# A decoder layer on one chip: convolution weights in two transfers, ScalarE's detour two units later, pieces made by GpSimd

## The edit

The convolution's weights are loaded in two transfers of 128 output channels each, the second behind the second half of x. TensorE projects the gate branch of the first half right behind its input projection, convolves the first half in two steps, and transposes the second half of x only then; the projection of the second half moves behind the first step sizes. ScalarE loads the silu table at the start and applies the silu to the first gate branch directly; its detour lies in unit 4, not 2, and takes the projection's 96 rows to SBUF at once. The second half's projections on TensorE move from units 0 and 1 to 2 and 3. GpSimd makes the pieces of B and C for the second half from that copy, and the mask's pieces, both of which VectorE made. The hunk that only names semaphores is left out.

```diff
@@ -166,7 +166,10 @@
         xsT = sb("xsT", [P, HV, TAPS - 1 + T])
         zT = sb("zT", [P, HALVES, HV, TH])
         uT = sb("uT", [P, HALVES, HV, TH])
-        dt_raw = sb("dt_raw", [DTR, HALVES, TH])
+        dt_raw = sb("dt_raw", [DTR, TH])
+        dbc_sb = sb("dbc_sb", [96, TH])
+        bc_rest = sb("bc_rest", [64, TH])
+        dt_rows = [dt_raw[:], dbc_sb[0:DTR, :]]
         bc_parts = sb("bc_parts", [96, HALVES, TH], BF16)
         soft = sb("soft", [P, 3, HALVES, HV, TH])
         e_dt, log_dt, r_dt = (soft[:, i] for i in range(3))
@@ -282,7 +285,7 @@
             return (2, 4)[hf]
 
         def z_bank(hf):
-            return (1, 3)[hf]
+            return 3
 
         def conv_bank(hf, g):
             return ((6, 7), (7, 7))[hf][g]
@@ -358,9 +361,10 @@
             sp.dma_start(x[:, 0], halves_in(0)).then_inc(ld["x0"], 16)
             sp.dma_start(const[:, 0:CONST_FIRST], cc[:, 0:CONST_FIRST]).then_inc(ld["x0"], 16)
             sp.dma_start(w_in[:], a["L0_attn_W_in"]).then_inc(ld["win"], 16)
-            sp.dma_start(conv_k[:], a["L0_attn_conv_k"].rearrange("k i o -> i k o")).then_inc(ld["conv"], 16)
+            sp.dma_start(conv_k[:, :, 0:P], a["L0_attn_conv_k"].rearrange("k i o -> i k o")[:, :, 0:P]).then_inc(ld["conv"], 16)
             sp.dma_start(small[:], a["small"]).then_inc(ld["conv"], 16)
             sp.dma_start(x[:, 1], halves_in(1)).then_inc(ld["x1"], 16)
+            sp.dma_start(conv_k[:, :, P:DI], a["L0_attn_conv_k"].rearrange("k i o -> i k o")[:, :, P:DI]).then_inc(ld["conv1"], 16)
             sp.dma_start(w_x[:], a["L0_attn_W_x"].rearrange("(h p) n -> p h n", p=P)).then_inc(ld["small"], 16)
             sp.dma_start(w_dt[:], a["L0_attn_W_dt"]).then_inc(ld["small"], 16)
             sp.dma_start(const[:, CONST_FIRST:CONST_SECOND], cc[:, CONST_FIRST:CONST_SECOND]).then_inc(ld["masks"], 16)
@@ -443,8 +447,11 @@
                 if hf:
 
                     pe.wait_ge(s["u_ready"], HV * HALVES)
+                else:
+
+                    pe.wait_ge(s["z_ready"], 1)
                 for h in range(HV):
-                    mm = pe.matmul(ps[:, dt_bank(hf, h), TH * hf * h:TH * hf * h + TH], w_dt[:, P * h:P * h + P], dt_raw[:, hf, :],
+                    mm = pe.matmul(ps[:, dt_bank(hf, h), TH * hf * h:TH * hf * h + TH], w_dt[:, P * h:P * h + P], dt_rows[hf],
                                    start=True, stop=True)
                     if h == HV - 1 or not hf:
 
@@ -470,16 +477,18 @@
                           stop=True).then_inc(s["simss_psum"], 1)
 
             pe.wait_ge(s["warm_ready"], 1)
-            warm_up(26)
+            warm_up(32)
             x_transposes_in(0)
             warm_up(8)
             pe.wait_ge(ld["win"], 16)
             project_in(0, 0, xs_bank(0), "xs_psum0")
-            x_transposes_in(1)
+            project_in(0, 1, z_bank(0), "z_psum")
             pe.wait_ge(ld["conv"], 32)
             pe.wait_ge(s["fills_ready"], 5)
-            convolve(0)
-            project_in(1, 0, xs_bank(1), "xs_psum0")
+            convolve(0, [0])
+            pe.wait_ge(ld["conv1"], 16)
+            convolve(0, [1])
+            x_transposes_in(1)
             pe.wait_ge(ld["small"], 32)
             project_dbc(0)
             gate_columns()
@@ -573,15 +582,13 @@
             UNITS = HALVES * PAIRS
             pe.wait_ge(s["sel_ready"], 1)
 
-            project_in(0, 1, z_bank(0), "z_psum")
+            project_in(1, 0, xs_bank(1), "xs_psum0")
             spread_b(0)
             spread_c(0)
+            spread_b(1)
 
             pe.wait_ge(s["e_ready"], HV)
             project_in(1, 1, z_bank(1), "z_psum")
-
-            pe.wait_ge(s["z_ready"], 1)
-            spread_b(1)
             context_t()
             convolve(1, [0])
             context_kv()
@@ -597,9 +604,9 @@
                     spread_values()
                 if u in (1, 2):
                     skip_term(0, u - 1)
-                if u == 0:
+                if u == 2:
                     project_dbc(1)
-                if u == 1:
+                if u == 3:
                     project_dt(1)
                 if u in (PAIRS + 3, PAIRS + 4):
                     skip_term(1, u - PAIRS - 3)
@@ -948,7 +955,7 @@
             def take_dt(hf):
 
                 dve.wait_ge(s["dbc_psum"], hf + 1)
-                dve.tensor_copy(dt_raw[:, hf, :], ps[0:DTR, dbc_bank(hf), 0:TH]).then_inc(s["dtraw_ready"], 1)
+                dve.tensor_copy(dt_raw[:], ps[0:DTR, dbc_bank(hf), 0:TH]).then_inc(s["dtraw_ready"], 1)
 
             def take_bc(hf):
 
@@ -977,7 +984,7 @@
 
                 if hf:
                     dve.wait_ge(s["logsum_ready"], 1)
-                    dve.wait_ge(s["bc_ready"], HALVES)
+                    dve.wait_ge(s["dtraw_ready"], HALVES)
                     step = bank(DELTA).rearrange("p (h t) -> p h t", h=HV)
                     dve.tensor_scalar(step, log_dt[:, 1], DT_MIN, DT_MAX, ALU.max, ALU.min).then_inc(s["delta_psum"], 1)
                     dve.wait_ge(s["delta_psum"], 1)
@@ -993,20 +1000,13 @@
 
             x_take(0)
             conv_input(0)
-            x_take(1)
             dve.wait_ge(ld["conv"], 32)
             dve.tensor_tensor(sim_sq[:], sim, sim, ALU.mult).then_inc(s["simsq_ready"], 1)
             for h in range(HV):
                 dve.tensor_scalar(diag_d[:, h, :], ident, skip_d[:, h:h + 1], None, ALU.mult).then_inc(s["diag_ready"], 1)
             dve.wait_ge(ld["masks"], 32)
             dve.tensor_copy(sel32[:], cst("sel32", 96).unsqueeze(2).to_broadcast([96, 32, P])).then_inc(s["sel_ready"], 1)
-            link(dve.tensor_copy(mask_f[:], mask_i[:]))
-            link(dve.tensor_scalar(mask_f[:], mask_f[:], -1.0, NEG, ALU.add, ALU.mult))
-            link(dve.tensor_copy(mask_small[0:1], mask_f[:]))
-            link(dve.tensor_tensor(mask_rest[32:33], mask_f[:], mask_small[0:1], ALU.subtract))
-            link(dve.tensor_copy(mask_small[32:33], mask_rest[32:33]))
-            dve.tensor_tensor(mask_small[64:65], mask_rest[32:33], mask_small[32:33],
-                              ALU.subtract).then_inc(s["masksmall_ready"], 1)
+            x_take(1)
             take_dt(0)
             take_bc(0)
             dve.wait_ge(s["simss_psum"], 1)
@@ -1060,7 +1060,7 @@
 
             def gated(hf):
                 dve.wait_ge(s["sum_done"], PAIRS * (hf + 1))
-                dve.wait_ge(s["silu_ready"], hf + 1)
+                dve.wait_ge(s["z_ready"], 1 + 2 * hf)
                 if hf:
 
                     dve.wait_ge(s["wout_psum"], 1)
@@ -1129,10 +1129,8 @@
             for u in range(UNITS):
                 scan_input(u)
                 scan(u)
-                if u == 3:
+                if u == 4:
                     cap(1)
-                if u == 4:
-                    take_bc(1)
                 if u == 6:
                     step_sizes(1)
                 if u == PAIRS + 2:
@@ -1355,14 +1353,10 @@
         @block.scalar
         def _(act):
 
-            def z_take(hf):
+            def gate_branch(hf):
                 act.wait_ge(s["z_psum"], hf + 1)
-                act.activation(zT[:, hf].rearrange("p h t -> p (h t)"), bank(z_bank(hf)), ACT.Copy).then_inc(s["z_ready"], 1)
-
-            def gate_branch(hf):
-                act.wait_ge(s["z_ready"], hf + 1)
-                z = zT[:, hf].rearrange("p h t -> p (h t)")
-                act.activation(z, z, ACT.Silu).then_inc(s["silu_ready"], 1)
+                act.activation(zT[:, hf].rearrange("p h t -> p (h t)"), bank(z_bank(hf)),
+                               ACT.Copy if hf else ACT.Silu).then_inc(s["z_ready"], 1)
 
             def conv_out(hf, g):
                 act.wait_ge(s["conv_psum"], HV * hf + g + 1)
@@ -1380,6 +1374,8 @@
                 act.wait_ge(s["ecap_ready"], hf + 1)
                 act.activation(log_dt[:, hf], e_dt[:, hf], ACT.Ln, bias=1.0).then_inc(s["log_ready"], 1)
 
+            act.preload_act_table_set("silu_and_others")
+            gate_branch(0)
             act.wait_ge(ld["conv"], 32)
             conv_out(0, 0)
             conv_out(0, 1)
@@ -1387,12 +1383,10 @@
             act.activation(exp_a[:], a_log, ACT.Exp).then_inc(s["expa_ready"], 1)
             act.wait_ge(s["expa_ready"], 1)
             act.activation(neg_a[:], exp_a[:], ACT.Copy, scale=-1.0).then_inc(s["nega_ready"], 1)
+            dt_exp(0)
+            dt_log(0)
             act.wait_ge(s["xs_psum0"], HALVES)
             act.activation(xsT[:, :, TAPS - 1 + TH:TAPS - 1 + 2 * TH], halves_of(xs_bank(1)), ACT.Copy).then_inc(s["xs_ready"], 1)
-            dt_exp(0)
-            z_take(0)
-            dt_log(0)
-            z_take(1)
             act.activation(gate_s[:], gates_in, ACT.Exp, scale=-1.0).then_inc(s["gexpneg_ready"], 1)
             act.wait_ge(s["ctxT_psum"], 1)
             act.activation(ctxT[:], ps[:, CTX, 0:S2], ACT.Copy).then_inc(s["ctxT_ready"], 1)
@@ -1401,16 +1395,18 @@
                 act.wait_ge(s["kv_psum"], 1)
```

(65 more changed lines are left out.)

## The computation

```python
xz = x @ W_in
xs, res = jnp.split(xz, 2, axis=-1)
xc = conv(xs, conv_k, 4 causal taps, 2 groups) + conv_b
u = silu(xc)
dbc = u @ W_x                       # 64 columns for dt, 16 for B, 16 for C
delta = clip(softplus(dbc[..., :64] @ W_dt + b_dt), DT_MIN, DT_MAX)
dA = exp(delta[..., None] * A);  dBu = delta[..., None] * u[..., None] * B[:, :, None, :]
h_t = dA_t * h_(t-1) + dBu_t;    y_t = sum over n of h_t * C_t
out = (y + u * D) * silu(res) @ W_out
```

## Baseline

| what | before |
|---|---|
| time, median of 3 runs (range) | 175.38 us (174.84 to 175.6) |
| profiled execution, its time | 176.04 us |
| its slowest core's span | 174.3 us |
| busy: TensorE, VectorE, ScalarE, GpSimd | 129.5, 121.8, 73.8, 68.2 us |
| share of the chain that ended last: VectorE, TensorE, issue, ScalarE | 35%, 30%, 12%, 10% |
| first scan starts, last scan starts | 25.59 us, 91.80 us |

### Profiler output for the unedited kernel

How to read it: one execution, slowest core, us unless ns; L and a number is a source line. 1 busy time by engine, 2 the same in 40 slices (tenths; PEclk the granted TensorE clock), 3 DMA queues, 4 the chain that set the end, 5 groups by cost and what they waited for, 6 DMA issues and landing times.

```text
span 174.3 us, 2327 instructions; the slowest of 8 cores (170.0 to 174.3 us)
## 1 busy us (share of the span) xinstructions
PE 129.5 (74%) x793; PEld 83.9 (48%) x799; DVE 121.8 (70%) x222; ACT 73.8 (42%) x165; POOL 68.2 (39%) x65
## 2 busy tenths in 40 slices
PE   6449992699755776587767777769679979999960
PEld 6348681335222222254322364447357958876640
DVE  0239799939999998999999990995562666025373
ACT  0005889788851965555511245355302022160310
POOL 1027205996929466653865110062051630000331
PEclk9978999569999789999999999999956999999996
DMA  2998970000000000000000000000000000000000
GB/s 48 266 260 230 246 190 5 0 0 2 2 0 0 0 0 0 0 0 4 2 0 0 0 4 0 0 2 4 0 0 6 0 0 0 4 0 0 0 0 17
DMA packets 9518, 5.62 MB, mean 32 GB/s; under 512 B 840, under 2 KB 9173, under 8 KB 9506
## 3 DMA queue, kind: packets, MB, share of 16 engines
q1 hardware_dynamic: 9506, 5.47, 12.2%
HBM read 5.40 MB, written 0.07 MB: 31 GB/s over the span
## 4 chain that ended last, share of the span: by engine, by line
DVE 35%; PE 30%; issue 12%; ACT 10%; POOL 5%; DMA 4%; SPq 1%; DVEq 1%; POOLq 0%; ACTq 0%
DVE states L1056 13%; DVE ps L1030 7%; DMA x<-in_x 4%; PE ps L787 4%; PE ps L797 3%; PE ps L428 3%; ACT decay L1427 3%; PE ps L677 2%; PE ps L778 2%; PE ps L438 2%; PE ps L649 2%; POOL soft L1638 1%; DVE xs_max L1152 1%; PE ps L891 1%; PE ps L523 1%
## 5 line engine op out<-in xcount | busy, mean ns | idle before, releaser
L523 PE MATMUL ps<-prod,const 128*128 128x512 f32 x60 | 32.2, 663 | 3.2 <-POOL prod L1638 3.1
L1638 POOL TENSOR_TENSOR prod<-states,c_rep 128x1024 f32<-128x1024 f32 x10 | 23.7, 2371 | 17.1 <-DVE states L1056 15.4
L1056 DVE TENSOR_TENSOR_SCAN states<-decay,ps 128x1024 f32<-128x1024 f32 x11 | 25.1, 2286 | 4.0 <-ACT carry L1439 2.8
L1649 POOL TENSOR_TENSOR rstd<-var_eps,minus_half 128x2 f32<-128x2 f32 (+1 forms) x6 | 3.9, 654 | 52.3 <-DVE var_eps L1089 52.3
L1030 DVE TENSOR_TENSOR ps<-du,ps 128x1024 f32<-128x1024 f32 x16 | 19.6, 1227 | 1.0
L1427 ACT ACTIVATE decay<-delta,neg_a 128x255 f32<-128x255 f32 x44 | 18.6, 497 | 0.6 <-DVE delta L990 0.6
L523 PEld LDWEIGHTS ps<-prod,const 128*128 128x128 f32 x60 | 11.3, 204 | 14.3 <-issue 9.5
L497 PE MATMUL ps<-bc_parts,sel 96*128 96x256 bf16 x32 | 6.5, 288 | 13.9 <-DVE ps L1030 13.9
L1638 POOL TENSOR_TENSOR prod<-states,late 128x1024 f32<-128x1024 f32 x5 | 11.7, 2349 | 8.6 <-DVE states L1056 8.5
L497 PEld LDWEIGHTS ps<-bc_parts,sel 96*128 96x128 bf16 x32 | 2.6, 100 | 24.8 <-issue 24.4
L1056 DVE TENSOR_TENSOR_SCAN states<-late,ps 128x1024 f32<-128x1024 f32 x5 | 11.4, 2286 | 0.7 <-DVE ps L1038 0.6
(11 more groups left out here) (243 smaller groups left out, 264.5 us busy)
## 6 DMA issues: line engine op xcount, KB each, us to landing
w<-in_L_ffn_w SPq DMA_DIRECT2D x2, 512.0 KB, 8.6
conv_k<-in_L_attn_conv_k SPq DMA_DIRECT2D x1, 512.0 KB, 5.5
w_k<-in_L_ffn_k_proj SPq DMA_DIRECT2D x1, 512.0 KB, 6.9
w_v<-in_L_ffn_v_proj SPq DMA_DIRECT2D x1, 512.0 KB, 8.2
w_q<-in_L_ffn_q_proj SPq DMA_DIRECT2D x1, 512.0 KB, 9.1
w_o<-in_L_ffn_o_proj SPq DMA_DIRECT2D x1, 512.0 KB, 8.7
const<-in_consts SPq DMA_DIRECT2D x1, 258.0 KB, 5.9
x<-in_x SPq DMA_DIRECT2D x2, 128.0 KB, 5.0
```

Of the source, the lines that this page charges most:

```text
L523: mm = pe.matmul(bank(y_bank(hf)), ident, products_of[u][:, HV * i:HV * (i + 1), :], start=(m == 0 and i == 0), stop=(m == PAIRS - 1 and i ...
L1056: dve.tensor_tensor_scan(states[:, u % 2].rearrange("p q t -> p (q t)"), decay[u % 3].rearrange("p q t -> p (q t)"), d_bu.rearrange("p q t ...
L1638: pool.tensor_tensor(products_of[u].rearrange("p (n h) t -> p n h t", n=2), states[:, u % 2].rearrange("p (n h) t -> p n h t", n=2), c_rep ...
```

## Timing with the edit

Slower: a run takes 4.1% more time than it did.

The changed kernel took 182.8 us (median of 6 executions, 181.22 to 183.92) against 175.68 us before: a ratio of 1.0412, interval [1.0344, 1.0481].

A forecast was written before the change was run, and what follows sets the result against it. Loads, first convolution and VectorE were taken to bound the path to the first scan, then VectorE to the sixteenth, about 3.65 us a unit. 175.38 - 2.7 (start) + 0.8 (middle) = about 173.4 us, range 171.4 to 175.3.

The forecast's parts named there:

- Behind scan 5, at 48.98 before, I expect the same distances.: From scan 5 to the kernel's end: all later distances stay as before, so nothing is gained or lost there.
- the prediction's way to the other side: Weights hardly sooner; TensorE adds states at half clock, holding scan 5 two us longer: 176.4 us; slower given 0.12.
- The start: Up to the first scan: sooner weights, moved transposes, table load and less idle TensorE take 2.7 us off.
- The weights' term: Before the first convolution: its first half waits for 0.25 MB less, so the weights come 1.5 us sooner.
- The middle: Scan 2 to scan 5: about 5.9 us lost in three units in place of 5.1, giving back 0.8 us.
- The chain: Detour from near 35.0: silus, projection, states, spreads, step projection, exp, then VectorE's cap and product; scan 5 starts near 47.
- The sum: Whole kernel: 175.38 - 2.7 + 0.8 = about 173.4 us; faster by over 0.5% given 0.70.

## Review

### Why the prediction was right or wrong

The prediction was 173.4 us, faster; the measured 182.8 us was slower by 4%.

**The main cause.** In all six executions behind 182.8 us some cores, 28 of 48 in all, ran at a mean granted TensorE clock of 0.79 to 0.82; in the one profiled the clock fell to 0.81 near 11 us and stayed there nearly to the end. On the profiled slowest core the part behind the last scan, in which TensorE sets the pace, took 90.26 us at a mean clock of 0.78; before it was 82.45 at 0.94. That is 7.81 us, and the span is 7.47 us longer. The chain that ended last lies on TensorE for 66 us of those 90. A core of the same execution that kept its clock needed 79.20 us for that part and 168.3 us in all, 13.4 us less with the same instructions. The kernel before is as slow when its clock falls: the two of its executions in which that came took 183.2 and 184.89 us.

**The step that failed** is "Behind scan 5, at 48.98 before, I expect the same distances." It held up to the last scan (42.69 us from scan 5 to it, against 42.82) and failed behind it, where 90.26 us came in place of 82.45. The prediction named the half clock only, as a local cost in the middle; a clock that falls early and stays down for the rest was in no term and not in the range, whose upper end was 175.3. That local cost came too, and it is not tied to the fall. In the profiled execution of the result, in a later one of the same kernel and in one with the start put back, scans 2 to 5 take 16.70 to 17.09 us on the cores on which TensorE adds the states at full clock and 17.35 to 17.62 where it does so at half clock (17.39 on one core at 0.81): well under the two us that the prediction's way to the other side gave it. Where TensorE is at half clock just ahead of ScalarE's detour as well, they take 19.02 to 19.66: three of the eight cores of the result, and one core at a mean clock of 0.93 with the start put back.

**The start**, forecast at 2.7 us off the first scan, came out larger. With the clock held, in a later set of executions, the slowest core has its first scan at 22.00 in place of 25.59, 3.59 us sooner; by the medians of the eight cores it is 3.10. The convolution began 2.43 us sooner on the slowest core (9.00 against 11.43), and took 3.69 in place of 5.00 us, since TensorE had not fallen to half clock ahead of it (1.00 from 12 to 14 us, 0.50 before). The weights' term was too large: forecast to come 1.5 us sooner, the first transfer landed 0.5 us sooner behind its issue (5.0 against 5.5, medians of the cores), and the small constants that the convolution waits for with it 1.05 us sooner (5.4 against 6.45). What TensorE stood idle for in the kernel before was the second half of x; on the slowest core the weights had landed some 3 us ahead of it. The prediction also left out the mask's pieces: with the new start alone put on the kernel before they held VectorE, on one core until 17.80 us, and no gain was left (175.74 us beside 175.9).

**The middle** was forecast to lose 0.8 us and lost 1.29 on the slowest core, 17.37 us from scan 2 to scan 5 in place of 16.08; the medians of the cores differ by 1.14. The chain was as told in the main: VectorE waits 5.29 us for ScalarE's `exp`, which it has to cap, and scan 5 starts at 46.68, forecast near 47. With the start put back as it was, the median of the cores is again 1.28 above before's and the kernel takes 1.0072 of before's time [1.0045, 1.01], so this part of the change is a loss that the earlier start pays for.

**The sum**, while the clock holds, is 172.95 us in one later set (0.9823 of before, [0.9797, 0.985]) and 173.94 in another (0.9849, [0.9806, 0.9893]), on either side of the forecast 173.4 (its terms add to 173.48). That it comes so near is in part luck: on the slowest core the start gave 0.89 us more than forecast and the middle took 0.49 more.

**What stays open** is what makes the clock fall. No part of the change alone accounts for it: with the new start alone put on the kernel before, the clock fell in 2 of 10 executions; with the start put back in the changed kernel in 3 of 8; with TensorE's idle stretch in the kernel before filled by seven multiplications in 3 of 11; in the kernel before in 2 of 59. In the changed kernel it fell in 6 of 6, then 1 of 5, then 0 of 7. With its first convolution held back, by 1.6 us on the core looked at, until all its weights and the second half of x had landed, it fell in 18 of 26, on two chips, 10 of 14 of them beside the changed kernel's 0 of 7. A shift as small as that can change the odds. In the two traces that show a fall it came within the first convolution or within 1.5 us behind its end. The chip or the hour seems to play in as well, and no run says which shift is safe. The Trainium skill, "TensorE: Matmul & The Clock Gate", in the section "Part 1: The HAM clock gate", under "Seeing it yourself", names a peak-current limit that takes a die to 13/16 of the clock. By that level the traces agree: 13/16 is 0.8125, and 0.81 was granted. The current itself no run here shows; with zeros fed to the projections and the first convolution the program kept its clock in 4 of 4 executions, but so did the changed kernel beside it in 7 of 7.

### What to carry to other kernels

When a kernel's end is paced by TensorE, look at the granted clock of every core before explaining a difference by instructions: the same program took 168.3 and 181.7 us on two cores of one execution. The same kernel took 182.8 us in one set and 172.95 and 173.94 in two others, so time a change in several sets, on more than one chip if possible, and count in how many executions the clock fell. Read a stage on all cores, not on the slowest alone: one core took 19.02 us from scan 2 to scan 5 where the other seven took 16.72 to 17.62. Moving work to an idle engine is worth only what the next wait leaves: the pieces left VectorE, and VectorE then waited 5.29 us for the later detour.

### What the runs showed of the hardware

- The granted clock has a level of 0.81 beside full and half rate. It came near 11 us on the four cores of the profiled execution, held until about 173 us on core 0 with short stretches at 0.5 between, and took neighbours together: 0 and 1, 4 and 5 there, 6 and 7 in the execution with the held-back convolution. The Trainium skill, "TensorE: Matmul & The Clock Gate", under "Seeing it yourself" in Part 1, says that the limit takes the whole die; here cores 2 and 3 kept 0.961 and 0.968 while 0 and 1, of the same die, had 0.797 and 0.807, so the measurement differs.
- GpSimd's cast of 24x1024 took 1.03 us on the slowest core of before, while VectorE made no cast, and 3.15 us in after, while VectorE's cast of 96x4096 ran. That is not the change's doing: on cores 4 and 6 of before, where the two casts begin together, GpSimd's took 3.17 us too, and on cores 0, 5 and 7, where GpSimd's began 0.13 to 0.14 us ahead, it took 1.10 to 1.12 and VectorE's 3.12 in place of 2.28. The rows of after, core 0, timeline:

```profile
11.49 2.29 DVE L1008 CAST sel<-const 96x4096 bf16<-96x4096 f32 x1 [2.60 <-DMA mask_i<-in_mask_BxS_ik]
11.52 3.15 POOL L1597 CAST sel<-const 24x1024 bf16<-24x1024 f32 x1 [10.29 <-DMA mask_i<-in_mask_BxS_ik]
```
